# A field-pair tower on one core: pairs in 31 groups of two by two units, hot ids by broadcast DMA, some turned rows on ScalarE, and a new order

### What is the reference?

```python
e = jnp.stack([tbl_0[ids[:, 0]], ..., tbl_31[ids[:, 31]]], axis=1)      # 512 x 32 x 64
idx_i, idx_j = np.triu_indices(F, k=1)
left = jnp.einsum('bpd,pde->bpe', e[:, idx_i, :], W)                    # W: 496 x 64 x 64
z = jnp.sum(left * e[:, idx_j, :], axis=-1)                             # 512 x 496
h = jnp.concatenate([z, dense_ctx], axis=1)                             # 512 x 512
h = jnp.maximum(h @ W_top1 + b_top1, 0.0)
h = jnp.maximum(h @ W_top2 + b_top2, 0.0)
y = h @ W_top3
```

### What does the change do?

The groups are cut anew: group 0 holds all pairs inside units (16 field pairs, no zeros), groups 1 and 2 the neighbours (2d+1, 2d), and 28 more take two units against two. So there are 31 groups, 124 mains. A row group is now four matmuls of 256 columns in place of two of 512; group 0 is sixteen of 64. The ways become A 46, D 20, P 9, C 49.

Hot ids come by two DMAs that write the same 2 KB to every partition; spreading, ACT's copies and two casts go. DVE compares four fields at a time (16 instructions of half the size), and the lookup is two steps, `h0` and `h1`, of 32 matmuls each, with main 22 between them. The ids of part 0 come by ACT's queue. The first eight pieces of `w` are no longer held back.

ACT takes some slots: an `a` behind a turn, `l` or `m` word means ACT copies or applies bias and maximum. These are 12 of 17 turns, one new step `u` that turns the hot units back to `rows` on PE, 7 of 12 layer-1 pieces and half of the last layer-2 piece. `left_taken` splits into `dve_taken` and `act_taken`. `sums` has room for all four parts and ACT clears it. Gathers and all sums stand in `ORDER`, whose words read `part:groupway` (a main), `part=group` (its sum), `part g unit` (a gather).

```diff
-    units(14, 0, 1, 2, 3),
...
+INSIDE = 0
+GROUPS = [None] + [[(2 * d + 1, 2 * d) for d in range(d0, d0 + GU)] for d0 in (0, GU)]
+GROUPS += [[(2 * a + j, 2 * b + i) for j in (0, 1) for i in (0, 1)] for a in range(1, NP // 2) for b in range(a)]
...
+    "l0.3 l0.0a 2:27A 2:16P 2=29 2=27 2:17D 2:19A 2:18A l0.1a 2=17 2:11A 2t0-7a 2:13D 2=19 2:15C 2:25C 3g14 3g4 3g15",
...
+            for d in range(2):
+                sp.dma_start(hot_ids[:, 4 * d:4 * d + 4, :], a["hot_ids"][4 * d:4 * d + 4, :].unsqueeze(0).to_broadcast([P, 4, PB])
+                             ).then_inc(hot_ids_loaded[d], 16)
+            load_hot(0)
+            load_w(W_ORDER[0])
+            load_hot(1)
...
-                if k < W_AHEAD:
-                    sp.wait_ge(rows_loaded[0][GATHERS[0][k // 2 + 1]], 32)
...
+            for step in STEPS:
+                if step[0] == "gather":
+                    if step[1] == 1 and step[1] not in [p for p, _ in had]:
+                        pool.wait_ge(later_ids_loaded, 16)
+                    fetch(*step[1:])
...
+            act.dma_start(ids[:, 0, :], a["ids"][:P, :]).then_inc(ids_loaded, 16)
...
+                act.wait_ge(left_done, DONE[made])
...
+                elif kind == "turn":
+                    _, part, n, count, _ = step
+                    halves = slot(step).rearrange("p (h c) -> p h c", h=2)[:, :, :D * count]
+                    act.activation(xt[:, part % 2, n:n + count, :].rearrange("p n (h b) -> p h n b", h=2),
+                                   halves.rearrange("p h (n b) -> p h n b", b=D), ACT.Copy).then_inc(act_taken, 1)
+                elif kind == "l1":
+                    _, i, k, _ = step
+                    at = block_at(k) if i == LAST_SPAN else 0
+                    act.activation(h1[:, k, :width(i)], slot(step)[:, at:at + width(i)], ACT.Relu, bias=b1[:, k:k + 1]
+                                   ).then_inc(act_taken, 1)
...
             def row_group(item):
-                _, part, g = item
-                n = GROUPS[g][0][0]
-                for half in range(2):
-                    own = slice(D * half, D * half + D)
-                    mm = pe.matmul(slot(item)[:, BANK * half:BANK * half + BANK], xt[own, part % 2, n, :],
-                                   w[own, g, :, :], start=True, stop=True)
+                _, part, g, _ = item
+                per = 1 if g in STEP_GROUPS else 2
+                for i in range(0, GU, per):
+                    for half in range(2):
+                        own = slice(D * half, D * half + D)
+                        col = BANK * half + P * i
+                        mm = pe.matmul(slot(item)[:, col:col + P * per], xt[own, part % 2, GROUPS[g][i][0], :],
+                                       w[own, g, i:i + per, :], start=True, stop=True)
...
-    nc = bacc.Bacc("TRN2", target_bir_lowering=False, num_devices=1)
+    nc = bacc.Bacc("TRN2", target_bir_lowering=False, num_devices=1, dynamic_dma_scratch_size=4096)
```

More of the change, by code:

```diff
@@ L86 @@
-NG = len(GROUPS)
-ORDER = [
[9 rows of a table removed]
[L104 to L120, removed]
-            elif kind == "s":
-                out.append(("sum",) + tuple(int(n) for n in rest.split(".")))
-            elif kind == "f":
-                out.append(("fold", int(rest)))
-            elif kind == "z":
-                out.append(("z", int(rest)))
-            elif kind in "eyd":
-                out.append(({"e": "early fold", "y": "early z", "d": "early l1"}[kind], int(rest)))
-            elif kind == "a":
-                out.append(("l1",) + tuple(int(k) for k in rest.split(".")))
-            elif kind in "bc":
-                out.append((f"l{2 + (kind == 'c')}", int(rest)))
-            else:
-                out.append(("main", at, int(word[:-1]), word[-1]))
-    return out
@@ L138, with step_of @@
-STEPS = steps()
+INSIDE = 0
+GROUPS = [None] + [[(2 * d + 1, 2 * d) for d in range(d0, d0 + GU)] for d0 in (0, GU)]
+GROUPS += [[(2 * a + j, 2 * b + i) for j in (0, 1) for i in (0, 1)] for a in range(1, NP // 2) for b in range(a)]
+NG = len(GROUPS)
+STEP_GROUPS = (1, 2)
+ORDER = [
[19 rows of a table added]
+]
+ACT_GROUPS = [23, 21, 11, 29, 27, 3, 0, 18, 19, 8, 14, 30]
+def step_of(word):
+    kind = next(c for c in word if not c.isdigit())
+    part, rest = word.split(kind, 1)
+    part = int(part) if part else 0
+    by_act = rest.endswith("a") and kind in "htlm"
+    rest = rest.rstrip("a") if by_act else rest
+    if kind == ":":
+        return ("main", part, int(rest[:-1]), rest[-1])
+    if kind == "=":
+        return ("sum", part, int(rest))
+    if kind == "g":
+        return ("gather", part, int(rest))
+    if kind == "t":
+        ends = [int(n) for n in rest.split("-")]
+        return ("turn", part, ends[0], ends[-1] - ends[0] + 1, by_act)
+    if kind == "l":
+        span, k = rest.split(".")
+        return ("l1", int(span), int(k), by_act)
+    names = {"h": "hot", "f": "fold", "z": "z", "m": "l2", "n": "l3"}
+    if kind in names:
+        return (names[kind], int(rest), by_act)
+    return ({"u": "unturn", "e": "early fold", "v": "early z", "d": "early l1"}[kind],)
@@ L173 @@
[L173 removed]
+HOT_OF = {n: item for item in ITEMS if item[0] == "hot" for n in (HOT_FROM + 2 * item[1], HOT_FROM + 2 * item[1] + 1)}
+TURN_OF = {(item[1], item[2] + i): item for item in ITEMS if item[0] == "turn" for i in range(item[3])}
+TURN_OF.update({(0, n): item for n, item in HOT_OF.items()})
+UNTURN = next(item for item in ITEMS if item[0] == "unturn")
+LAYER1 = {item[1:3]: item for item in ITEMS if item[0] == "l1"}
+LAYER2 = {item[1]: item for item in ITEMS if item[0] == "l2"}
@@ L212 @@
-INSIDE = [g for g in range(NG) if any(m is None for _, m in GROUPS[g])]
-LATEST = [g for part, g in reversed(MAINS) if part == LAST and g not in ACT_GROUPS + INSIDE][:16 - len(ACT_GROUPS)]
-FIRST = ACT_GROUPS + LATEST
-SECOND = [g for g in range(NG) if g not in FIRST]
+COL_BUFS = 14
+COL_FROM = len(HOT_FIELDS)
+ACT_BUFS = 4
+DVE_BUFS = 2
+POOL_BUFS = 2
+EARLY = STEPS.index(("early fold",))
+LATE = [step[2] for step in STEPS[EARLY:] if step[0] == "sum"]
+FIRST = ACT_GROUPS[:max(NACT)] + [g for g in LATE if g not in ACT_GROUPS[:max(NACT)]]
@@ L217 @@
+FIRST += [g for g in range(NG) if g not in FIRST and WAY[LAST, g] != "C"][:16 - len(FIRST)]
+assert len(FIRST) == 16
+DENSE = NG
+SECOND = [g for g in range(NG) if g not in FIRST] + [DENSE]
 PLACE = {g: (c, q) for c, gs in enumerate([FIRST, SECOND]) for q, g in enumerate(gs)}
-NZ = 4
+assert all(step[0] != "sum" or step[1] < LAST or WAY[step[1:]] != "C" or step[2] in SECOND for step in STEPS[:EARLY])
 def z_place(g, half, i, o):
@@ L825 @@
+HOT_OF_PART0 = {(0, n) for n in range(HOT_FROM, NP)}
 def kernel(**inputs):
```

730 lines of the change are left out of this document (352 added, 378 removed), and 31 rows, old and new, of tables (GATHERS, ORDER).

### What did one profiled run look like?

How to read it: one execution, slowest core, us unless ns; L and a number is a source line. 1 busy time by engine, 2 the same in 40 slices (tenths; PEclk the granted TensorE clock), 3 DMA queues, 4 the chain that set the end, 5 groups by cost and what they waited for, 6 DMA issues and landing times.

```text
span 203.9 us, 6825 instructions
## 1 busy us (share of the span) xinstructions
PE 196.6 (96%) x2188; PEld 133.9 (66%) x2188; DVE 183.2 (90%) x193; ACT 172.0 (84%) x1640; POOL 143.9 (71%) x181
## 2 busy tenths in 40 slices
PE   7698999999999999999999999999999999999994
PEld 7696766577765774776756664885754735665993
DVE  4461999999999999999999999999999999999832
ACT  2200799999998999999989999999999999999800
POOL 5777777777777767777677877767767898895300
PEclk9969999999999999999999999999999999999999
DMA  4965687778492111111111101111111100000000
GB/s 137 319 218 150 201 259 210 235 238 259 141 307 57 27 29 27 29 26 31 29 26 29 29 8 26 32 24 29 27 23 26 21 3 2 2 3 3 3 0 0
DMA packets 11099, 16.54 MB, mean 81 GB/s; under 512 B 3752, under 2 KB 3752, under 8 KB 10936
## 3 DMA queue, kind: packets, MB, share of 16 engines
q1 hardware_dynamic: 7224, 12.17, 18.7%
q0 software_dynamic: 3840, 3.94, 9.4%
HBM read 16.10 MB, written 0.00 MB: 79 GB/s over the span
## 4 chain that ended last, share of the span: by engine, by line
PE 91%; DVE 4%; DMA 2%; issue 2%; ACT 0%; POOL 0%; DVEq 0%; POOLq 0%
PE left L678 29%; PE left L688 27%; PE zsum L702 13%; PE left L754 6%; PE left L657 5%; PE left L764 4%; PE left L668 2%; DMA rows<-tbl_dram,ids 2%; PE zsum L728 2%; PE left L640 1%; DVE prod_act L532 1%; PE left L748 1%; PE left L738 1%; PE zsum L643 1%; PE spread_more L643 1%
## 5 line engine op out<-in xcount | busy, mean ns | idle before, releaser
L483 ACT ACTIVATE prod_act<-prod_act 128x64 f32<-128x64 f32 x816 | 167.8, 647 | 15.1 <-DVE prod_act L532 15.1
L483 ACT ACTIVATION_READ_ACCUMULATOR prod_act<-prod_act 128x1 f32 x816 | 166.3, 558 | 0.0
L428 POOL DMA_INDIRECT rows<-tbl_dram,ids x120 | 114.1, 951 | 40.6 <-issue 27.5
L554 DVE TENSOR_TENSOR prod_col<-left,xt 128x1024 f32<-128x1024 f32 x59 | 69.9, 1217 | 0.3
L678 PE MATMUL left<-w,xt 64*128 64x512 f32 x276 | 68.6, 606 | 0.9 <-DVE xt L509 0.8
L688 PEld LDWEIGHTS left<-xt,w 64*128 64x128 f32 x944 | 57.4, 188 | 16.9 <-issue 7.2
L532 DVE TENSOR_TENSOR prod_act<-left,rows 128x1024 f32<-128x1024 f32 x51 | 61.1, 1216 | 1.8 <-PE left L678 1.7
L688 PE MATMUL left<-xt,w 64*128 64x128 f32 x944 | 61.5, 277 | 0.1
L678 PEld LDWEIGHTS left<-w,xt 64*128 64x128 f32 x276 | 23.0, 187 | 19.7 <-issue 8.1
L440 POOL TENSOR_TENSOR prod_pool<-prod_pool 128x512 f32<-128x512 f32 (+4 forms) x45 | 27.3, 607 | 4.9 <-DVE prod_pool L532 2.0
L702 PE MATMUL zsum<-prod_col,selector 128*32 128x256 f32 x472 | 30.6, 384 | 0.1
(11 more groups left out here) (47 smaller groups left out, 78.6 us busy)
## 6 DMA issues: line engine op xcount, KB each, us to landing
w<-pair_w_dram SPq DMA_DIRECT2D x32, 256.0 KB, 3.7
rows<-tbl_dram,ids POOLq DMA_INDIRECT x120, 2.5
w<-tbl_dram SPq DMA_DIRECT2D x4, 256.0 KB, 4.4
w<-w_top_dram SPq DMA_DIRECT2D x1, 1024.0 KB
z<-tbl_dram SPq DMA_DIRECT2D x2, 256.0 KB, 2.9
h<-tbl_dram SPq DMA_DIRECT2D x2, 256.0 KB, 5.3
w<-w_top_dram SPq DMA_DIRECT2D x1, 512.0 KB
z<-dense_t_dram SPq DMA_DIRECT2D x16, 2.0 KB
```

The source lines that it names most:

```text
L428: pool.indirect_dma_start(out=rows[:, part % ROW_BUFS, n, h, :], out_offset=None, in_=a[f"tbl_{f}"], in_offset=bass.IndirectOffsetOnAxis(a ...
L483: op = act.activation(p, p, ACT.Copy, accum_out=act_sums[:, 2 * P * (part % 2) + k:2 * P * (part % 2) + k + 1])
L554: op = dve.tensor_tensor(out, inp, other, ALU.mult)
```

### How fast was the old version?

| | |
|---|---|
| median of 3 runs | 206.15 us (205.14 to 206.35) |
| span of the profiled execution | 203.9 us |
| PE busy | 196.6 us (96%) |
| DVE busy | 183.2 us (90%) |
| ACT busy | 172.0 us (84%) |
| POOL busy | 143.9 us (71%) |
| DMA | 16.54 MB, mean 81 GB/s |

### What was predicted before the run?

PE, DVE and ACT were taken as full at once, with hardly any room gained on DVE: 18.9 + 165.2 + 3.0 = 187.1, 13.3 more makes span 200.4, plus 2.25 outside, 202.7 us; 8 in 10 range 198.9 to 208.9.

### Did it help?

The edit saved 1.1% of the run time.

The changed kernel takes 203.74 us (median of 4 runs, 203.26 to 203.79) against 206.14 for the kernel before: a ratio of 0.989, 95% interval 0.986 to 0.992. That is 1.2% faster, 1.0 us above the forecast. The profiled execution took 203.78 with a span of 201.8, so 1.98 us lie outside the span.

The account below looks back on a forecast made before the run.

Parts of the forecast that it names:

- The beginning: Up to DVE's product of main 23: starts at 18.9 us; between 17.4 and 20.9 was named as right.
- the landing of the tables: Before the lookup: 1.57 MB at 339 GB/s, 4.6 us, after about 2.1 latency and an issue in the first us, 7.4.
- The slow stretch: First half of the lookup: one 3 us stretch at granted clock 0.50 after PE idles, 3.4 + 1.5 us.
- Gathers: POOL's gathers: 1.25 us each, cost nothing at the start; rival of gathers 4 us later, 204.7, given no chance of its own.
- gathers over 1.25 apart: A sign that the prediction is wrong: POOL's gathers come more than 1.25 us apart.
- DVE's work: Whole list falls 1.4 us; from main 23 on 165.2 us owed, plus 3.0 idle, new product shapes at the old price.
- PE's room: PE's work over the kernel falls by 6.1 us, with group 0 taken at 1.5 us.
- PE shows gaps: A sign that the prediction is right: PE has gaps in its work.
- ACT's queue: Slower rival: slots ACT must free wait behind row sums in parts 1 to 3; idle 9.6 for 3.0, 209.3 us; slower 0.15, nearly all this.
- My line for a piece of 256 columns on ACT: Bias-and-maximum pieces on ACT: 385 ns for 256 columns, from the line through 240 columns at 373 and 512 at 597.
- The end: Behind DVE's last product: 13.3 us with PE's lead over DVE at 1.2, bounds 12.4 and 14.4; 14.5 from PE's last main.
- the cover of 1 us that I gave POOL: At the end: POOL's last sum ends about 2.5 us after the last product, the fold comes 3.5 after, hidden by about 1.

Follow-up runs that it names:

- the five others: Profiles of five follow-up kernels that leave the changed kernel's beginning as it is; main 23's product starts at 19.88 to 20.83 us in them.
- e4_bcast_split: Changed kernel with the second broadcast of hot ids issued behind the first four hot tables; 203.02 us, ratio 0.984.
- e11: Changed kernel with the last of the eight matmuls of each column group done twice, more work for TensorE alone; 211.11 us, ratio 1.025.
- e1_warm: Changed kernel with 20 warming matmuls on TensorE in place of 8; 202.04 us, ratio 0.979.
- e12_w_held: Changed kernel with 20 warming matmuls and the first pieces of weights held back until gathers have landed; four runs took 201.48 to 205.31 us.
- e5_turns_dve: Changed kernel with all turns copied by VectorE, the `a` struck from 12 turn words; 209.78 us, ratio 1.019.

### Why the prediction came out as it did

**The beginning** was mis-sized, by 2.5 us in this profile and 1.0 to 1.9 in the five others; 21.43 lies outside the 17.4 to 20.9 that I had named as right, the five others inside. Its failed step is the landing of the tables: 7.4 from 1.57 MB at 339 GB/s. They came at 9.15, 8.8 to 9.4 elsewhere. By stage, the DMA rate is last in each line:

```profile
0.00:4.00 4.00, 2.48 (x11) 2.48 (x12) 1.31 (x5) 2.81 (x3) 0.78 (x7) 1.00 0.40 122
4.00:7.00 3.00, 1.30 (x7) 1.01 (x5) 2.57 (x7) 0.47 (x1) 1.93 (x2) 1.00 0.89 266
7.00:9.20 2.20, 0.74 (x6) 0.38 (x6) 2.20 (x7) 0.00 (x0) 1.90 (x2) 1.00 1.06 410
```

The rate is low early, but that is the small part: 1.29 MB were moved by 7.0 us and 1.57 by 7.7, only 0.3 later than forecast. By 9.2 it was 2.19 MB. So 0.6 MB that the sum did not hold, most of it from loads issued behind the tables, moved before the last table had landed. How much of the other 1.4 us this sharing costs, and how much passes between the last byte and the semaphore, no run parts. That bytes ahead of the tables count was right (`e4_bcast_split`).

The slow stretch was right, in kind and in its cause: 4.9 us stands against 5.89 here and 4.6 to 5.2 in the five others, four of which show a granted clock of 0.50 inside the first half. That the two where it isn't on record (this one and `e11`) were slow for the same reason is inferred from their pace. From the end of that half to main 23's product I had 6.6 us, and it took 6.4.

**Gathers** I priced at nothing at the start. The ids came by ACT's queue beside the broadcast and landed late: before, the second gather starts at 4.15, and now the first one starts at 4.77. The sign "gathers over 1.25 apart" came true there: the first four start at 4.77, 6.19, 7.72 and 11.29. That is hidden by the late lookup and becomes the bound once the lookup is faster (`e1_warm`). Rule and row agree only half: the Trainium skill's turn by turn between queues (DMA: Bandwidth & Descriptors, Queues, rings and completion order) keeps gathers moving, but main 22's came 2.8 us sooner once the weights were held (`e12_w_held`).

**DVE's work** was right: products and sums 1.13 and 1.12 apart, the new shapes at the old price (mean 1,216 ns for group 0's, 1,215 for the rest). Idle time came out at 2.4 for 3.0 (167.6 less the 165.2 owed). That DVE is the bound of the middle is shown by `e5_turns_dve`, us for us.

**PE's room** was wrong, and it did not matter to the forecast, since I took no gain from it. Group 0 takes 1.73 us on the chain, 1.5 was taken, 1.78 was the bound; 0.9 in all. The sum also left out that at its own price of 0.87 for 0.86 the 69 row groups that stay cost 0.7 more. And I subtracted 6.1 us from an engine without knowing how much it had been over or under DVE before. The run that adds work to PE says about 2 are left. The sign "PE shows gaps" was absent: it is busy for 165.79 of 167.64 us.

**ACT's queue**, the slower rival at 0.15, did not appear: 0.6 us of waits for turned rows, ACT done 2.7 us behind DVE's last product. ACT waits for PE's turns instead. The relus left on DVE took 205.27, and the prediction had 205.2 for that; this is luck, since it added 2.5 to a time that was 1.0 too low, and the medians differ by 1.5. My line for a piece of 256 columns on ACT (385 ns) was far off 624, without harm: it is hidden work.

**The end** was 0.6 shorter than forecast. From PE's last main, where its next piece starts at 187.07, to the end of the span are 14.7 us, 14.5 forecast. The step that was off is PE's lead over DVE's last product: 2.0 us, near the 2.1 of before, where I took 1.2. The fold comes 3.1 us after the last product, when PE has done the pieces ahead of it; ACT, DVE and POOL all end within 0.5 us ahead of that, so the cover of 1 us that I gave POOL was 0.26.

So the forecast's mechanism, VectorE full and ScalarE and TensorE with work hidden beside it, held in the middle. That the time stayed within the forecast's 204.1, by 0.4 us, is partly luck: 2.5 us too little at the start met 1.5 too much behind it.

### What carries over to other kernels?

When two engines are full together, the cheapest way to learn which has room is to add a known amount of work to each alone and see how much of it comes out in the stretch where both are full: here 7.0 of 7.0 us on VectorE and 8.8 of 11.0 on TensorE. Price a beginning by the landing times of early transfers, not by the bytes ahead at the loaded rate, and keep TensorE busy to the moment when its data lands; a dozen more idle matmuls were worth 1.7 us. Before a reduce goes to the engine that runs ahead, move its place in the order back by as many steps as that engine leads.

### Unexpected behaviour of the hardware

- TensorE ran at half its pace after standing idle from 5.3 to 7.8 us: 30 records in 3.00 us, as at 0.50 before. Where the record reaches back, as in `e5`, it shows 0.50. In the reordered end's profile such a stretch fell into the second half of the lookup, with 0.50 on record (22 records from 16 to 18 us), after PE had waited 1.75 us for the copy ahead of main 22.
- A view's 1.00 can stand for no record at all: the changed kernel's trace has none ahead of 14.04 us and `e11`'s none ahead of 11.16, and their slow stretches lie there. The pace of the matmuls tells. The Trainium skill (TensorE: Matmul & The Clock Gate, Seeing it yourself) warns that the clock's events in a profile can be unreliable; the records missing here bear that out.
- A ninth matmul of 64 rows and 128 columns on the same half of the array as the one before it costs 0.225 us, where eight that alternate between the halves cost 0.111 each.
- A broadcast of 256 KB of hot ids from 2 KB landed after a median of 4.4 us, a table of 256 KB behind it after 5.8.
